# Second causal attention: the mask is added by VectorE in PSUM instead of by products on TensorE

## The edit

The two mask products per row tile and their bf16 operands go. A float32 mask of 512 columns is kept in SBUF: 384 columns of zero, then the triangular tile; row tile i reads its last (i + 1) * 128 columns. VectorE now runs one tensor_tensor_reduce per head: it adds mask and scores, multiplies by -1, writes the result back over the scores in PSUM, and gathers the minimum, which is the negated maximum. ScalarE exponentiates with scale -1 and waits for each head's own maximum. The hardware loop over batches 1 and 2 becomes a Python loop, written out as instructions.

```diff
-    with engine.Fori(1, B - 1) as b:
+    for b in range(1, B - 1):
         batch(b, True, True, True)
...
-    c.ident_bf = c.sb("ident_bf", [P, P], BF16)
-    c.causal_bf = c.sb("causal_bf", [P, P], BF16)
+    c.causal_mask = c.sb("causal_mask", [P, S])
...
-    pool.tensor_copy(c.ident_bf[:], c.ident[:]).then_inc(c.wb_scaled, 1)
-    pool.tensor_copy(c.causal_bf[:], c.causal[:]).then_inc(c.wb_scaled, 1)
+    pool.memset(c.causal_mask[:, 0:S - P], 0.0).then_inc(c.wb_scaled, 1)
 
...
                 for q_part, k_part in ((0, 2), (1, 2), (0, 3)):
                     for a in range(2):
                         rows = slice(HD_B * a, HD_B * (a + 1))
-                        pe.matmul(ps[:, 2 * (i % 2) + a, 0:w], part(p, q_part)[rows, q], part(p, k_part)[rows, 0:w],
-                                  start=(q_part, k_part) == (0, 2), stop=False)
-                for a in range(2):
-                    mm = pe.matmul(ps[:, 2 * (i % 2) + a, i * P:w], c.ident_bf[:], c.causal_bf[:],
-                                   start=False, stop=True)
+                        mm = pe.matmul(ps[:, 2 * (i % 2) + a, 0:w], part(p, q_part)[rows, q],
+                                       part(p, k_part)[rows, 0:w],
+                                       start=(q_part, k_part) == (0, 2), stop=(q_part, k_part) == (0, 3))
...
                 dve.wait_ge(c.s_ps, nth(b, SCORES, n + 1))
                 if i == 0:
                     dve.wait_ge(c.s_exp, nth(b, 2 * SCORES, 8 * (p - 7)))
-                dve.tensor_reduce(c.neg_max_b[:, 2 * p:2 * p + 2, i], ps[:, at:at + 2, 0:(i + 1) * P], AX_X,
-                                  ALU.max, negate=True).then_inc(c.s_max, 1)
+                w = (i + 1) * P
+                for a in range(2):
+                    s = ps[:, at + a, 0:w]
+                    dve.tensor_tensor_reduce(out=s, in0=s, in1=c.causal_mask[:, S - w:S], scale=-1.0,
+                                             scalar=FLOAT_MAX, op0=ALU.add, op1=ALU.min,
+                                             accum_out=c.neg_max_b[:, 2 * p + a, i:i + 1]).then_inc(c.s_max, 1)
...
                 w = (i + 1) * P
-                act.wait_ge(c.s_max, nth(b, SCORES, TILES * p + i + 1))
                 if i == 0:
                     act.wait_ge(c.xp_ps, nth(b, 3 * HEADS, 6 * (p - 1)))
                     act.wait_ge(c.den_ok, nth(b, PAIRS, p - 4))
                 for a in range(2):
                     h = 2 * p + a
+                    act.wait_ge(c.s_max, nth(b, 2 * SCORES, 8 * p + 2 * i + a + 1))
                     act.activation(p_at(p, a)[:, ROW_AT[i]:ROW_AT[i] + w], ps[:, 2 * (i % 2) + a, 0:w], ACT.Exp,
-                                   bias=c.neg_max_b[:, h, i:i + 1], accum_out=c.sum_b[:, h, i:i + 1])\
+                                   scale=-1.0, bias=c.neg_max_b[:, h, i:i + 1], accum_out=c.sum_b[:, h, i:i + 1])\
                        .then_inc(c.s_exp, 1)
```

More of the change, by code:

```diff
@@ L29 @@
 EPS = 1e-5
+FLOAT_MAX = 3.0e38
 HEADS = 16
@@ L144, in memory @@
     c.xt = c.sb("xt", [P, S + 1])
-    c.causal = c.sb("causal", [P, P])
     c.v_b = c.sb("v_b", [P, TILES, HEADS * HD_B])
@@ L244, in later_loads @@
     for dst, src in ((c.v_b[:].rearrange("p t n -> p (t n)")[:, 0:3 * HEADS * HD_B], d["wb"]),
-                     (c.causal[:], d["causal"]), (c.bqkb[:], d["bqkb"])):
+                     (c.causal_mask[:, S - P:S], d["causal"]), (c.bqkb[:], d["bqkb"])):
         sp.dma_start(dst, src).then_inc(c.wb_loaded, 16)
@@ L274, in split_later_weights @@
     w = slice(n * n_q, (n + 1) * n_q)
-    pool.wait_ge(c.wb_scaled, 4)
+    pool.wait_ge(c.wb_scaled, 3)
     pool.tensor_copy(c.wb_hi[:, w], raw[:, w]).then_inc(c.wb_high, 1)
```

## The computation

```python
QKV = inputs @ Wqkv_w.T + Wqkv_b              # [4, 512, 3*16*64]
scores = einsum('bhqd,bhkd->bhqk', Q, K) / sqrt(64)
mask = where(row[None, :] > row[:, None], -inf, 0.0)
scores = scores + mask
m = max(scores, axis=-1, keepdims=True)
z = exp(scores - m)
S = z / (sum(z, axis=-1, keepdims=True) + ghost)
A = einsum('bhqk,bhkd->bhqd', S, V)
return A @ Wo_w.T + Wo_b
```

## The kernel as it stood

| what | value |
|---|---|
| time, median of 3 (lowest to highest) | 715.12 us (715.08 to 716.63) |
| profiled execution: its own time, its span | 714.59 us, 712.8 us |
| TensorE matmul busy (PE) | 660.2 us, 93% |
| TensorE weight load busy (PEld) | 390.1 us, 55% |
| VectorE busy (DVE) | 504.4 us, 71% |
| ScalarE busy (ACT) | 429.3 us, 60% |
| GpSimd busy (POOL) | 170.6 us, 24% |
| mean granted TensorE clock | 0.953 of full speed |

### One profiled run, no edit

One profiled execution on the slowest core, in us unless ns is written; L12 is line 12 of the kernel. 1 busy time (PEld: TensorE's weight loads), 2 busy tenths in 40 slices (PEclk: granted clock), 3 DMA queues, 4 the chain that ended last, 5 costly groups with the idle time before them and its releaser, 6 DMA issues. The chain is left out here.

```text
span 712.8 us, 12942 instructions
## 1 busy us (share of the span) xinstructions
PE 660.2 (93%) x4416; PEld 390.1 (55%) x4416; DVE 504.4 (71%) x1013; ACT 429.3 (60%) x1037; POOL 170.6 (24%) x199
## 2 busy tenths in 40 slices
PE   3999999999998856899999999999999999999894
PEld 2543444444433334566656776656766656766483
DVE  4888878888887535667777657867477867477764
ACT  2178878788787632666666546666466666457431
POOL 5567684364230101001120100110001111001210
PEclk9589999999999975999999999999999999999996
DMA  8000000000000000000000000000000000000011
GB/s 262 11 1 2 1 1 2 1 1 1 0 1 2 1 0 1 1 1 1 1 1 1 1 1 2 1 2 0 0 0 0 0 1 1 1 1 1 1 31 29
DMA packets 8201, 6.64 MB, mean 9 GB/s; under 512 B 1232, under 2 KB 7632, under 8 KB 8016
## 3 DMA queue, kind: packets, MB, share of 16 engines
q1 hardware_dynamic: 7568, 5.85, 2.6%
q10 hardware_dynamic: 576, 0.07, 0.1%
HBM read 4.87 MB, written 1.05 MB: 8 GB/s over the span
## 5 line engine op out<-in xcount | busy, mean ns | idle before, releaser
L1496 ACT ACTIVATE probs<-ps,neg_max_b 128x128 f32<-128x128 f32 (+3 forms) x256 | 133.0, 524 | 110.6 <-DVE neg_max_b L1346 110.4
L807 DVE TENSOR_REDUCE neg_max<-ps 128x1 f32<-128x512 f32 x256 | 161.4, 683 | 30.2 <-PE ps L642 29.2
L928 ACT ACTIVATE probs<-ps 128x512 f32<-128x512 f32 x256 | 138.7, 602 | 41.7 <-PE ps L649 41.6
L1346 DVE TENSOR_REDUCE neg_max_b<-ps 128x2 f32<-128x256 f32 (+3 forms) x128 | 105.2, 822 | 46.4 <-PE ps L1152 43.7
L1586 POOL TENSOR_TENSOR inv_wide<-inv_b,zero 128x512 f32<-128x512 f32 x32 | 33.2, 1038 | 329.8 <-PE ps L1185 308.2
L1149 PE MATMUL ps<-stack 64*128 64x128 f32 (+3 forms) x768 | 93.5, 348 | 1.8 <-DVE stack L1335 1.8
L1177 PE MATMUL ps<-ident,probs 128*128 128x128 f32 x640 | 93.1, 276 | 1.8 <-ACT probs L1503 0.7
L649 PE MATMUL ps<-q_stack,stack 32*128 32x512 f32 x256 | 86.9, 502 | 3.5 <-ACT probs L928 2.3
L1199 PE MATMUL ps<-probs,v_b 128*64 128x256 f32 (+3 forms) x512 | 89.9, 451 | 0.0
L1177 PEld LDWEIGHTS ps<-ident,probs 128*128 128x128 f32 x640 | 71.4, 141 | 31.3 <-ACT probs L1503 24.4
L1149 PEld LDWEIGHTS ps<-stack 64*128 64x128 f32 x768 | 57.1, 185 | 46.5 <-issue 32.0
(11 more groups left out here) (138 smaller groups left out, 912.4 us busy)
## 6 DMA issues: line engine op xcount, KB each, us to landing
v_b<-in_wb SPq DMA_DIRECT2D x1, 1536.0 KB, 8.1
x_res<-in_x SPq DMA_DIRECT2D x4, 256.0 KB, 4.3
out<-x_res SPq DMA_DIRECT2D x4, 256.0 KB, 2.3
bvb<-in_bvb SPq DMA_DIRECT2D x1, 512.0 KB, 6.6
wob<-in_wob SPq DMA_DIRECT2D x1, 512.0 KB, 7.7
probs<-in_wka SPq DMA_DIRECT2D x1, 256.0 KB, 3.9
probs<-in_wqa SPq DMA_DIRECT2D x1, 256.0 KB, 4.1
ident<-in_ident ACTq DMA_DIRECT2D x1, 64.0 KB, 3.3
```

What stands on the lines that cost most here:

```text
L807: dve.tensor_reduce(c.neg_max[:, s % 2, j + a, qt:qt + 1], ps[:, n_bank(("N", s, i, a)), :], AX_X, ALU.max, negate=True).then_inc(c.n_free, 1)
L928: act.activation(probs(j + a, kt), ps[:, t_bank(("T", n, a)), :], ACT.Exp, scale=SCALE_A)\
L1346: dve.tensor_reduce(c.neg_max_b[:, 2 * p:2 * p + 2, i], ps[:, at:at + 2, 0:(i + 1) * P], AX_X, ALU.max, negate=True).then_inc(c.s_max, 1)
L1496: act.activation(p_at(p, a)[:, ROW_AT[i]:ROW_AT[i] + w], ps[:, 2 * (i % 2) + a, 0:w], ACT.Exp, bias=c.neg_max_b[:, h, i:i + 1], accum_out= ...
```

## Timing with the edit

Change in run time: -1.8%.

The kernel after took 702.75 us (702.34 to 704.97, 4 runs) against 715.88 us (715.08 to 716.92, 4 runs) before: ratio 0.982, 95% interval 0.980 to 0.984, a gain of 12.9 us by the ratio (11.5 to 14.3). The profiled execution took 702.63 us, with a span of 700.8 us. The forecast was 702 us.

A forecast was written before the change was run, and what follows sets the result against it. The prediction took TensorE to bound the second attention: 715 us less 17 for the mask products, plus 4 given back through VectorE's queue, about 702 us, 8 in 10 between 691 and 718.

The forecast's parts named there:

- What bounds the stage: Second attention: TensorE sets the pace, busy 48.72 to 50.00 us of every 50 at full granted clock.
- The price of the products: TensorE, second attention: removing 256 mask products, 0.12 us a pair, 15 us for 128 pairs, relieves 15 to 20 us.
- the margin on top: TensorE around the mask products: draining and switching weights may add as much again as 15 us, mostly kept by following transposes.
- VectorE's extra work: VectorE, second attention: two fused instructions per paired reduce add 1.0 us per pair of heads, 32 us in all, mostly hidden.
- The other way that the prediction named: Fused form near 1.0 us per 512 columns, VectorE becomes the bound, about 728 us; slower at all got 0.15.
- The give-back of 3 to 6 us: Second attention: copies and low parts queued behind VectorE's longer maxima sometimes hold TensorE, costing 3 to 6 us.
- ScalarE's earlier start: ScalarE's first exponentials may start after one head's maximum, some 0.45 us sooner at 512 columns.
- The loop: Loop over batches: writing it out should change nothing, as the last batch outside it shows the same busy shares.

## Afterwards

### Why the prediction was right

**The main cause.** The 256 mask products lay on the path of TensorE, which had hardly any idle time in this stage, and their removal is nearly the whole gain. With the products left out alone (so without the causal mask inside the diagonal tiles), and VectorE's old reduce and the loop kept, the kernel took 702.78 us against 715.41 (ratio 0.9798, interval 0.9769 to 0.9828), the same median as with the whole change (702.75 us, ratio 0.982), though two of its six executions took 699.3 us. With the products put back beside VectorE's new form it took 714.59 us (ratio 0.9984, 0.9969 to 0.9999), all but the time before. The ordinary step of one pair of heads was 11.96 us with the products and 11.52 us without them, with VectorE's old form and with its new one. From the first to the last widening of the reciprocals, a GpSimd instruction once per pair of heads, the second attention took 372.76 us before, 371.73 us with the products put back beside the new form, and 358.63 us after: 13.1 of the 14.1 us go with the products, and 1.0 us with the rest of the change.

**What bounds the stage: right.** The prediction took TensorE for the bound, from its 48.72 to 50.00 busy us of every 50 at full granted clock. After the change it is as full, 48.67 to 50.00 us between 400 and 650 us.

**The price of the products: right in its method, and the margin on top was too much.** They are booked at 36.5 us busy, 224 ns each, but a pair starts 0.12 us before the next product, and the prediction counted 15 us from that, and up to 5 us on top for draining and switching weights, 17 us in the sum. The measured step gives 0.44 us for four pairs, 0.11 us a pair, 14 us for 128; the stage from the first to the last widening of the reciprocals shrank by 14.1 us. The allowance on top is not there: the idle time of 0.36 us ahead of the mask's weight load moved to the next product's weight load and stayed. The Trainium skill, TensorE: Matmul & The Clock Gate, section Back-to-back issue gap, gives about 81 ns for a product of 128 columns in a sustained stream of weight loads and products, which would be 0.16 us a pair, and N / 2.4 + 2.5 ns, 56 ns for 128 columns, for the isolated gap at full clock, 0.11 us a pair. These products had a weight load each, and yet the trace agrees with the isolated figure: 0.11 to 0.12 us.

**VectorE's extra work: the direction right, the size half.** The prediction doubled the 746 ns listed for another VectorE instruction of 512 columns, set that against the 1224 ns of the paired reduce, and expected 1.0 us more per pair of heads, 32 us in all. These are durations with overlap. From start to start two heads of 512 columns took 1.27 us after and 1.14 before; at 384 columns it was 1.00 and 0.87. Some 0.13 us for each of four row tiles makes 0.5 us per pair of heads, 17 us in all, and the page shows 14.6 us more busy time. VectorE was to rise to roughly 88% of the stage; it is busy for 71 to 81% in stretches of 50 us. The other way that the prediction named, 1.0 us per 512 columns with VectorE as the bound and about 728 us, did not come: the instruction is listed at 0.715 us and holds the engine for about 0.63 us. The accumulator read is an instruction of its own, 142 ns, 256 times, 36.4 us, and hides: it starts together with the next instruction. The Trainium skill, VectorE: DVE Perf Modes, section Two Vector instructions with no wait between them, says that an operation which also writes out its accumulator is two instructions; the trace agrees.

**The give-back of 3 to 6 us: wrong.** It was to come from VectorE's copies and low parts, for which TensorE waits, queued behind the longer maxima. The steps of the kernel after (11.52 us) are no longer than those without any VectorE change (11.52), nor is the stage (358.63 us against 360.74, in which a low-clock stretch cost about 1.4), so nothing was held on balance. The mechanism exists: with a separate add and a paired reduce in place of the fused instruction, and ScalarE waiting for the pair again, the kernel took 766.02 us, its steps 13.24 us, and TensorE waited for VectorE's low parts. There the 512-column row tile alone held VectorE for about 2.4 us, in place of 1.27. That the sum came out at 702 us is in part luck: this term and the margin on the products cancelled, 17 less 4 where the chip had 14 and nothing, less about 1 us lost elsewhere.

**ScalarE's earlier start: real, worth little.** Its wait ahead of the 512-column exponentials fell from 13.3 to 5.7 us, but TensorE set the pace. With the products put back beside it, the new form on VectorE and ScalarE gained at most 0.3% (ratio 0.9969 to 0.9999), in part at the change of batch, where two steps took 23.20 us instead of 23.35 to 23.48. That this comes from ScalarE's earlier start was not shown by itself.

**The loop: right within its noise.** The prediction put writing the loop out at nothing. Alone, in the kernel before, it gave 716.99 us, ratio 1.0016 (1.0001 to 1.0031), with the same 11.96 us steps.

**What stays open.** The stage gained 14.1 us in the profiles, the whole span 12.0 us (712.8 to 700.8), and the kernel 12.9 us by its ratio. In the profiles the difference was lost at both ends: the first widening came 1.5 us later than before (300.90 against 299.37 us), and from the last widening to the end of the span it took 41.3 us against 40.7. Ahead of the first widening the granted clock fell at other moments. The windows of the kernel after, columns: busy us of TensorE, weight load, VectorE, ScalarE, GpSimd, then the clock:

```profile
150.00:160.00 10.00, 9.45 (x52) 3.88 (x44) 6.83 (x11) 6.48 (x13) 3.28 (x6) 0.83 0.01 2
...
270.00:285.00 15.00, 9.63 (x40) 6.90 (x38) 8.62 (x24) 4.40 (x7) 2.48 (x3) 0.76 0.00 1
285.00:300.00 15.00, 12.54 (x66) 8.64 (x68) 9.35 (x32) 7.90 (x25) 0.00 (x0) 0.77 0.00 1
```

Before, the clock was 1.00 in 150 to 160 us, and the low stretch lay ahead of 285 us:

```profile
270.00:285.00 15.00, 9.63 (x28) 6.71 (x28) 8.09 (x22) 3.80 (x6) 2.48 (x3) 0.52 0.00 0
285.00:300.00 15.00, 12.53 (x91) 8.62 (x91) 9.44 (x17) 9.00 (x29) 0.63 (x1) 1.00 0.01 2
```

So not every low stretch counts against the kernel after. Its first scores of the second attention began only 0.3 us later than before (285.86 against 285.54 us); the other 1.2 us arose behind them, where the clock was low after and not before.

The kernel before with its loop written out shows the same low clock (0.83 and 0.77) and its first widening at 302.19 us. From 150 to 160 us the clock was 0.66 to 0.83 in the four kernels with the loop written out and 1.00 in the two that kept it; from 285 to 300 us it was low (0.79) in one that kept it as well. These are single traces. Whether the layout of the program causes this, or the moment at which the clock falls differs by chance, was not tried.

### What to carry to other kernels

Price an instruction from its start to the start of the next one on its engine, not by its listed duration: the mask products, listed at 224 ns each, were worth 0.11 us a pair, and the fused VectorE form cost 0.13 us more per row tile and not 0.28. When an engine is full for whole stages, work moved off it comes back in time one for one, as long as the receiving engine's queue still delivers before its results are needed; here it did with 0.5 us more per step of 11.5 us, and no longer with 3.3 us more, the separate adds of 1223, 946, 691 and 425 ns. A busy share doesn't tell where that limit is: at 77% VectorE already held TensorE, through the order of its queue.

### What the runs showed of the hardware

- An add and a minimum over two operands, written back in place in PSUM, ran near the rate of a plain reduce: 715 ns at 512 columns and 313 ns at 128, so 402 ns for 384 columns, 1.05 ns a column; the paired reduce needs 1224 - 425 = 799 ns for 768 columns, 1.04 ns a column. The second operand and the write back cost next to nothing per column.
- The same short wait of TensorE can cost more than itself at one time and not at another. In the kernel with the products taken out alone TensorE was idle for 1.44 us up to 369.36 us, and the granted clock was 0.84 from 370 to 380 us, a mean of its two levels, 2.4 and 1.2 GHz; the two steps there took 23.97 us. At the next change of batch it was idle for 1.42 us, the clock stayed at 1.00, and the two steps took 22.59 us. That the wait brought the clock down is not shown; it came just ahead. The window (columns as above), and then TensorE's timeline:

```profile
370.00:380.00 10.00, 10.00 (x59) 6.26 (x59) 6.30 (x12) 5.34 (x15) 0.66 (x1) 0.84 0.00 0
```

```profile
369.36 0.49 PE L331 MATMUL ps<-xn_hi,wb_hi 128*128 128x512 f32 x1 [1.44 <-ACT inv_chan L1506]
...
466.75 0.50 PE L331 MATMUL ps<-xn_hi,wb_hi 128*128 128x512 f32 x1 [1.42 <-ACT inv_chan L1506]
```

  TensorE was busy for all 10 us from 370 to 380 us, so there only the clock column tells of it.
